# Shift rows, maxima and context loads placed sooner in a four-layer attention kernel

### What does this kernel compute?

```python
def _ada_ln(x, c, W_ss, b_ss):            # a0: both x and the context go through this
    mu = jnp.mean(x, axis=-1, keepdims=True)
    var = jnp.mean((x - mu) ** 2, axis=-1, keepdims=True)
    h = (x - mu) / jnp.sqrt(var + EPS)
    ss = jax.nn.silu(c) @ W_ss + b_ss
    ...
kv = (xkv @ Wkv + bkv).reshape(B, Lkv, 2, nh, dh)
scores = jnp.einsum('bqhd,bkhd->bhqk', q, k) / jnp.sqrt(jnp.float32(dh))
attn = jax.nn.softmax(scores, axis=-1)
out = jnp.einsum('bhqk,bkhd->bqhd', attn, v).reshape(B, Lq, H)
return x_q + (out @ Wp + bp)
...
kv = (context @ kv_w + kv_b)              # c1: the context as it is
...
kv_c = _ln(context) @ W_kvc + b_kvc       # c2: the context normalized again, the same LN over a token
```

### Which lines change?

The maxima of a cross group are spread over 13 tiles and run three tiles ahead of where the group's turn would put them: the last three tiles of a group hold the first steps of the group after the next. The shift rows of a cross group become a piece in MISC, with one wait at tile 11: the first half is copied behind tile 11, the second behind tile 12. ScalarE handles a piece of a cross tile between the tile's two exponentials instead of behind them. The context of the next batch is loaded sooner, the pieces t, k and v stand at earlier slots, d and e are made in strips of 32 columns, the key pieces of c1 have slots of their own, and the statistics of `a0` are kept for all batches (MV) and read again by `c2`. The first two shift steps on VectorE are two reductions.

```diff
-NO_BANK = ["square", "norm", "ctx_scale", "ctx_norm"] + STATS
+SHORT = ["mean", "var", "q", "k0", "k1", "k2", "k3", "d", "e", "y"]
+NO_BANK = ["square", "norm", "ctx_scale", "ctx_norm"] + STATS + ["low%d" % g for g in range(NG)]
 
...
             self.prep = ["mean", "square", "var", "norm", "q"]
             if ctx:
-                self.prep += STATS + ["ctx_scale", "ctx_norm", "t0", "t1", "t2", "t3"]
+                self.prep += (STATS if name == "a0" else []) + ["ctx_scale", "ctx_norm", "t0", "t1", "t2", "t3"]
             self.prep += ["k0", "k1", "k2", "k3", "v0", "v1", "v2", "v3"]
         else:
...
         return [j for j in range(self.nm) if min(j * spread // self.nm, n - 1) == t]
 
+    def early(self, first, end):
+
+        return [j for j in range(self.nm) if first <= j * self.nt // self.nm < end]
+
     def prep_slots(self, host):
...
             if self.cross:
-                at.update({n: 5 + j * 8 // 13 for j, n in enumerate(STATS)})
-                at.update(ctx_scale=12, ctx_norm=12, t0=18, t1=19, k0=20, k1=22, t2=23, t3=24, k2=26, k3=28)
-                at.update(v1=38, v2=40, v3=45)
+                at.update({n: j * 8 // 13 for j, n in enumerate(STATS)})
+                at.update(ctx_scale=8, ctx_norm=8, t0=14, t1=15, k0=16, k1=18, t2=19, t3=20, k2=21, k3=23)
+                at.update(v1=36, v2=40, v3=42)
+                if self.raw:
+                    at.update(k0=10, k1=15, k2=17, k3=19)
         else:
             at = dict(mean=0, square=0, var=1, norm=1, q=2, v0=5)
             if self.cross:
...
+            if ph.cross:
+                for g in range(NG if nxt else NG - 1):
+                    pieces += [(g * ph.nt + ph.nt - 2, "rows", "r%d" % g), (g * ph.nt + ph.nt - 1, "rows", "low%d" % g)]
         self.pieces = sorted(pieces, key=lambda x: x[0])
         self.uses = [(role, n) for _, role, n in self.pieces if n not in NO_BANK]
         self.slots = 1 if ph is None else ph.nt * NG
 
+    def group(self, g):
+
+        return (self.ph, self.b, g) if g < NG else (*self.nxt, g - NG) if self.nxt else None
+
+    def maxima(self, g, t):
...
+
+        ahead, far, nt = self.group(g + 1), self.group(g + 2), self.ph.nt
+        if not self.ph.cross or not ahead or not ahead[0].cross:
+            return [(*ahead, j) for j in ahead[0].maximum_at((t, nt))] if ahead else []
+        if t >= nt - EARLY:
+            p = t - (nt - EARLY)
+            return [(*far, j) for j in far[0].early(p, p + 1)] if far and far[0].cross else []
+        return [(*ahead, j) for j in ahead[0].early(t + EARLY, t + EARLY + 1)]
+
...
+    def maxima_behind(self, g, t):
+
+
+        if self.ph.cross or g < NG - 1 or t < self.ph.nt - 1 or not self.nxt or not self.nxt[0].cross:
+            return []
+        return [(*self.nxt, 1, j) for j in self.nxt[0].early(0, EARLY)]
+
     def owner(self, role):
         return {"post": self.prev, "prep": self.nxt}[role]
...
 
         found = [(r, n) for s, r, n in self.pieces if s == slot]
+        if found and found[0] in [("rows", "r%d" % g) for g in range(NG)]:
+            return [], found
         return found[:1], found[1:]
 
...
+        MV = sb("MV", [128, B, len(CROSS_TILES), 2], f32)
         CL = sb("CL", [128, len(CROSS_TILES)], f32)
...
-            def prepare(el):
+            def load_context(el, used):
+
+                ph, b = el.nxt
+                wait(sp, "misc_full", used)
+                if ph.raw:
+                    sp.dma_start(CT[:, 0:S], ctxT[ds(b, 1)].rearrange("o d s -> (o d) s")).then_inc(
+                        sem("ctx_loaded"), 16)
+                else:
+                    sp.dma_start(CN[:, 0:FULL, :], ctxN[ds(b, 1), 0:FULL * 128, :].rearrange(
+                        "o (p t) d -> (o p) t d", t=FULL)).then_inc(sem("ctx_loaded"), 16)
+                    sp.dma_start(CN[0:LAST, FULL, :], ctxN[ds(b, 1), FULL * 128:S, :].rearrange(
+                        "o p d -> (o p) d")).then_inc(sem("ctx_loaded"), 16)
+
+            prepared = []
+
+            def prepare(el, then=None):
...
-
-                    wait(sp, "misc_full", el.misc)
-                    if ph.raw:
-                        sp.dma_start(CT[:, 0:S], ctxT[ds(b, 1)].rearrange("o d s -> (o d) s")).then_inc(
-                            sem("ctx_loaded"), 16)
-                    else:
-                        sp.dma_start(CN[:, 0:FULL, :], ctxN[ds(b, 1), 0:FULL * 128, :].rearrange(
-                            "o (p t) d -> (o p) t d", t=FULL)).then_inc(sem("ctx_loaded"), 16)
-                        sp.dma_start(CN[0:LAST, FULL, :], ctxN[ds(b, 1), FULL * 128:S, :].rearrange(
-                            "o p d -> (o p) d")).then_inc(sem("ctx_loaded"), 16)
+                prepared.append(el)
+                if ph.cross and (len(prepared) == 1 or not prepared[-2].nxt[0].cross):
+                    load_context(el, el.misc)
                 if el is plan[0].el["before"]:
                     sp.dma_start(X[:, 2 * N:B * N], xT[:, 2 * N:B * N]).then_inc(sem("rest_loaded"), 16)
...
                 for g in range(NG):
+                    if then and then.nxt[0] is ph and g == (NG - 1 if ph.raw else NG - 2):
+                        load_context(then, el.use("prep", "v3" if ph.raw else "t3") + 1)
                     if el.ph is None:
...
@@ -1091,9 +1162,19 @@
 
                 if name in NO_BANK:
                     return
+                use = el.use(role, name)
+                wait(pe, "misc_free", use)
+                if role == "rows":
+                    ph, b, g = el.group(int(name[1]) + 1)
+                    pe.wait_ge(sem("shift_ready"), ph.c.at("shift_ready", b, g + 1))
+                    for half in range(2):
+                        for r in range(4):
+                            last = nc.tensor.matmul(MISC[ROWS_AT[half]:ROWS_AT[half] + 2, r * 128:(r + 1) * 128],
+                                                    NMB[g % 2][:, 4 * half + r, :], IDB[:, :], start=True, stop=True)
+                    last.then_inc(sem("misc_full"), 1)
+                    return
...
-                    pe.wait_ge(sem("rows_done"), at("rows_done", b, 2 * g + half + 1))
+                    use, pair = rows_at[ph.name, b, g]
+                    if use is not None and half:
+                        pe.wait_ge(sem("misc_free"), use + 1)
+                    else:
+                        pe.wait_ge(sem("rows_done"), pair + half + 1)
...
-                elif j == 1:
-                    wait(pe, "rows_done", at("rows_done", b, 2 * g))
-                if j >= 2:
-                    pe.wait_ge(sem("max_done"), at("max_done", b, g * ph.nm + j - 1))
+                elif j == 1 and rows_before(ph, b, g) and rows_before(ph, b, g)[0] is None:
+                    pe.wait_ge(sem("rows_done"), rows_before(ph, b, g)[1] + 2)
+                wait(pe, "max_done", at("max_done", b, g * ph.nm + j - 1))
...
-                    ahead = (ph, b, g + 1) if g + 1 < NG else (*el.nxt, 0) if el.nxt else None
+                    ahead = el.group(g + 1)
                     for t in range(ph.nt):
-                        js = ahead[0].maximum_at((t, ph.nt)) if ahead else []
+                        js = el.maxima(g, t)
...
-                            maximum(*ahead, j, then)
-                        if ahead and t == ph.shift_tile:
+                            maximum(*j, then)
+                        if ahead and not ph.cross and t == ph.shift_tile:
                             shift_rows(*ahead)
                         for piece_ in behind:
-                            piece(el, *piece_)
+                            piece(el, *piece_, then if piece_[1] in SHORT else 128)
+                        for j in el.maxima_behind(g, t):
+                            maximum(*j)
...
@@ -1269,6 +1358,13 @@
             act.wait_ge(sem("weights_loaded"), 16)
 
             def piece(el, role, name):
+                if role == "rows":
+                    g, half = el.group(int(name[-1]) + 1)[2], int(name[:3] == "low")
+                    act.wait_ge(sem("misc_full"), el.use(role, "r" + name[-1]) + 1)
+                    nc.scalar.copy(QP[g][MR:MR + 2, half * 2 * N:(half + 1) * 2 * N],
+                                   MISC[ROWS_AT[half]:ROWS_AT[half] + 2, :]).then_inc(
+                        sem("misc_free" if half else "rows_done"), 1)
+                    return
                 ph, b = el.owner(role)
...
-                    act.wait_ge(sem("stats_done"), at("stats_done", b, 1))
-                    nc.scalar.activation(CL[:, :], MV[:, :, 1], ACT.Ln, bias=w(ph.eps)).then_inc(sem("ctx_log"), 1)
+                    if ph.name == "a0":
+                        act.wait_ge(sem("stats_done"), at("stats_done", b, 1))
+                    nc.scalar.activation(CL[:, :], MV[:, b, :, 1], ACT.Ln, bias=w(ph.eps)).then_inc(sem("ctx_log"), 1)
                     act.wait_ge(sem("ctx_log"), at("ctx_log", b, 1))
...
                     for t in range(ph.nt):
```

(92 more changed lines are left out.)

1 line of the change is left out of this document (removed).

### What did one profiled run look like?

How to read it: one execution, slowest core, us unless ns; L and a number is a source line. 1 busy time by engine, 2 the same in 40 slices (tenths; PEclk the granted TensorE clock), 3 DMA queues, 4 the chain that set the end, 5 groups by cost and what they waited for, 6 DMA issues and landing times.

```text
span 6274.1 us, 225170 instructions
## 1 busy us (share of the span) xinstructions
PE 5577.9 (89%) x99544; PEld 3439.1 (55%) x99544; DVE 4131.0 (66%) x6523; ACT 4303.3 (69%) x8158; POOL 986.0 (16%) x1660
## 2 busy tenths in 40 slices
PE   5999999989878899999999878699999999998998
PEld 3555555555544455565556444355555555555665
DVE  5777777677555677777777355477777777754443
ACT  3777777777766688788887566467777777763333
POOL 3121121121111111111111011111221211200000
PEclk9999999999999999999999899899999999999999
DMA  2222212222112222222222011222222222211110
GB/s 89 83 67 65 85 57 75 73 61 79 42 57 66 86 74 69 75 86 77 77 67 76 11 59 57 70 61 85 69 63 85 67 65 85 65 52 32 46 57 26
DMA packets 230088, 414.17 MB, mean 66 GB/s; under 512 B 23904, under 2 KB 131472, under 8 KB 228624
## 3 DMA queue, kind: packets, MB, share of 16 engines
q1 hardware_dynamic: 229136, 400.04, 21.3%
HBM read 316.81 MB, written 83.14 MB: 64 GB/s over the span
## 4 chain that ended last, share of the span: by engine, by line
PE 63%; ACT 14%; DVE 10%; issue 4%; DMA 4%; POOL 3%; SPq 2%; DVEq 0%; ACTq 0%; POOLq 0%
PE bank L1087 23%; PE pair L1087 15%; PE bank L1195 12%; ACT P L1329 6%; DVE MX L1493 5%; ACT QP L1340 2%; DMA QP<-scr_q 2%; ACT REST L1300 2%; PE bank L700 2%; PE bank L691 1%; PE pair L627 1%; ACT KSF L1299 1%; PE pair L1182 1%; PE bank L1114 1%; DMA scr_ks<-KSF 1%
## 5 line engine op out<-in xcount | busy, mean ns | idle before, releaser
L1329 ACT ACTIVATE P<-bank 128x512 f32<-128x512 f32 (+1 forms) x5504 | 3185.4, 599 | 1080.0 <-PE bank L1087 1003.5
L1493 DVE TENSOR_REDUCE MX<-pair 128x2 f32<-128x802 f32 x3072 | 2927.6, 987 | 1088.5 <-PE pair L1087 1062.3
L1087 PE MATMUL bank<-QP,KP 128*32 128x256 bf16 (+2 forms) x40192 | 2167.9, 275 | 232.9 <-ACT P L1329 177.5
L1087 PE MATMUL pair<-KP,QP 96*32 96x401 bf16 (+2 forms) x25336 | 1801.3, 337 | 144.9 <-DMA QP<-scr_q 108.4
L1087 PEld LDWEIGHTS bank<-QP,KP 128*32 128x32 bf16 (+2 forms) x40192 | 1057.8, 96 | 1326.5 <-ACT P L1329 292.4
L1195 PE MATMUL bank<-P,VA 128*25 128x256 f32 (+1 forms) x22016 | 1739.1, 384 | 19.1 <-issue 18.6
L1087 PEld LDWEIGHTS pair<-KP,QP 96*32 96x32 bf16 (+1 forms) x25336 | 691.6, 97 | 347.3 <-DVE MX L1493 129.9
L1195 PEld LDWEIGHTS bank<-P,VA 128*25 128x25 f32 (+1 forms) x22016 | 625.7, 104 | 205.7 <-issue 76.9
L1497 DVE TENSOR_REDUCE MX<-pair 128x4 f32<-128x1024 f32 x256 | 311.3, 1222 | 332.3 <-PE pair L1087 331.5
L1618 POOL COPY VA<-VN 128x416 f32<-128x416 f32 (+1 forms) x320 | 140.7, 440 | 2360.8 <-PE bank L1195 2283.9
L1340 ACT CAST QP<-pair 2x512 bf16<-2x512 f32 x640 | 339.4, 576 | 144.1 <-PE pair L1182 132.2
(11 more groups left out here) (242 smaller groups left out, 4189.4 us busy)
## 6 DMA issues: line engine op xcount, KB each, us to landing
KP<-scr_k SPq DMA_DIRECT2D x768, 225.1 KB
QP<-scr_q SPq DMA_DIRECT2D x960, 48.0 KB
CN<-ctx_n SPq DMA_DIRECT2D x40, 768.0 KB
scr_k<-KSF SPq DMA_DIRECT2D x48, 600.8 KB, 3.2
scr_k<-KSF SPq DMA_DIRECT2D x48, 600.0 KB, 3.3
CT<-ctx_t SPq DMA_DIRECT2D x24, 800.5 KB, 4.5
KP<-scr_ks SPq DMA_DIRECT2D x128, 144.0 KB
scr_q<-QS SPq DMA_DIRECT2D x80, 192.0 KB, 2.1
```

Of the source, the lines that this page charges most:

```text
L1087: last = nc.tensor.matmul(out[c:c + m, :], lhsT[:, c:c + m], rhs, start=start, stop=stop)
L1329: nc.scalar.activation(P[v % 2][0:kt, half * 2 * N:(half + 1) * 2 * N], SC[half][0:kt, :], ACT.Exp, scale=SCALE).then_inc(sem("probs_full" ...
L1493: nc.vector.tensor_reduce(MX[:, r, c:c + 2], MP[j % 2][:, :].rearrange("p (t k) -> p t k", t=2)[:, :, 0:SPANS[0][1]], AX.X, ALU.max).then_ ...
```

### How long did it take before?

| what | value |
|---|---|
| time, median of 3 runs | 6274.12 us (6273.49 to 6276.48) |
| the profiled execution: its own time, span | 6276.06 us, 6274.1 us |
| TensorE matmul busy | 5577.9 us (89%) |
| TensorE weight load busy | 3439.1 us (55%) |
| VectorE busy | 4131.0 us (66%) |
| ScalarE busy | 4303.3 us (69%) |
| GpSimd busy | 986.0 us (16%) |
| mean granted TensorE clock | 0.975 |
| chain that ended last, by engine | PE 63%, ACT 14%, DVE 10%, issue 4%, DMA 4%, POOL 3%, SPq 2% |

### What was predicted before the run?

TensorE was taken to bound the three cross attentions, with 321 us idle in all; half of it, about 67 + 36 + 57 = 160 us, was taken as gained, giving 6,114 us, range 6,020 to 6,200 us.

### Faster or slower?

The edit saved 2.5% of the run time.

The changed kernel takes 6119.88 us (median, 6116.53 to 6122.4) against 6275.3 us for the kernel before in the same session: ratio 0.9752, 95% interval 0.9735 to 0.9769, 155 us less. The profiled execution has a span of 6114.7 us.

A forecast was written before the change was run, and what follows sets the result against it.

The forecast's parts named there:

- half of TensorE's idle time: In the three cross attentions, half of TensorE's idle 134 + 72 + 115 us taken as gained: about 160 us.
- The statistics are VectorE work off the path: In the third cross attention, dropping the token statistics removes VectorE work off the path; no gain was given for it.
- The wait for the rows goes: At most group boundaries, TensorE's weight loads stop waiting for ScalarE's shift-row copies: 38.4 us over 25 waits, 1.5 us each.
- The lead: In cross groups, shift rows go out two tiles ahead of their use, behind maxima that end three tiles sooner.
- About half of each copy comes back as a wait: Both row copies stay on ScalarE, beside exponentials in tiles about as full as TensorE's; about half of each returns as wait.
- Maxima over 13 tiles fill two tiles: In cross groups, maxima over 13 tiles instead of 11 fill two tiles in which TensorE waited for ScalarE; no separate size.
- The ceiling of 321 us from TensorE's idle time: Over the three cross attentions, removed waits can give at most TensorE's idle time, 321 us; the matmuls stay the same.
- The group length: In the cross attentions, 16 maxima a group, so 22.6, 20.8 and 22.0 us a group, 4,184 us in all.
- The way to slower: Pieces between a cross tile's two exponentials delay the second and TensorE: 0.2 us more over 192 groups, 6,310 us; chance 0.06.

### Why was the prediction right, and where it was not?

**The main cause.** The 155 us come from three things. One set of token statistics is a third: sharing them between the first and the third attention, and nothing else, took the kernel before from 6271.7 to 6224.2 us (47 us), and making them twice again took the changed kernel from 6119.9 to 6175.9 us (56 us). The new places of the maxima and the rows together are 70 us: with both put back the kernel took 6189.9 us. The rows' new place alone, with the maxima in their old one, cost time (6212.5 us). ScalarE's handling of the small pieces between a tile's two exponentials is 27 us: with it put back alone, 6147.2 us. 47 + 70 + 27 = 144 of the 152 us between the medians of those runs. Parts measured in different company need not add up, so the 8 us left are no measure of the rest: the slots, the strips, the sooner context load and the two reductions on VectorE were not tested one by one.

**The total was right, 6,114 us forecast and 6,119.9 us measured, and its terms were not.** The forecast gave the three cross attentions 67, 36 and 57 us: half of TensorE's idle time, a share for which no row stood. From their first group to their last they gained 57, 16 and 85 us, and all else gave 1 us. That the errors nearly cancelled is luck. With the statistics made twice, which the forecast held to cost nothing, all the rest of the change gave 96 us (6271.7 to 6175.9 us) of the 160 forecast.

**"The statistics are VectorE work off the path" failed.** The forecast gave no cost to them; VectorE was busy for about 74% of these stretches. But the statistics of a batch stood in eight successive tiles of one group, two in five of them. There, VectorE went from a statistic (0.28 us) and an aggregation (0.18 us) straight to a maximum (0.96 us), and TensorE waited: the start-to-start times of two tiles, 1.67 and 1.06 us without the statistics, were 2.49 and 2.47 us with them, and with a third tile the loss was 2.6 us in each batch of the third attention.

**"The wait for the rows goes" was half right.** It went from 1.5 us in 25 cases to 0.67 us in 35 in 800 us. The lead was misread: the maxima end one tile sooner than before, at tile 9 instead of 10, not three, and the rows are made at tile 11 in both kernels. Two copies of 0.58 us still stand in ScalarE's queue, where each tile already has two exponentials of 0.60 us and takes 1.21 to 1.22 us. **"About half of each copy comes back as a wait" was mis-sized.** With the maxima in their old place, the rows in the small bank made the kernel 22.6 us slower (6212.5 against 6189.9 us), with two waits of 0.83 us a group where there was one of 1.43; there, more came back than went. In the second attention the three tiles at each of a batch's four group boundaries then took 21.6 us instead of 21.1. In the changed kernel, with the maxima moved as well, they took 20.4 us although each boundary held one maximum more.

**"Maxima over 13 tiles fill two tiles" held in its direction.** A tile with two maxima and no small product takes 1.56 to 1.59 us, with one 1.21 to 1.29, with none 1.06 to 1.10: filling the two empty tiles is not free, but there are fewer tiles of two. Sixteen over 11 tiles make five such tiles, over 13 three. Spread so far, the maxima need some lead, or they would end too late for the rows; with it the rows have maxima beside them. Both moves together are worth the 70 us; what the maxima's move gives with the rows in their old place was not measured. Three tiles of lead is one too many: with two the kernel took 6062.0 us. The tile of two maxima then coincides with the one in which ScalarE copies a row, which is the likely reason and is not tested.

**The ceiling of 321 us from TensorE's idle time was no ceiling.** In eight batches of the second attention the idle time rose from 38.3 to 40.2 us while the batches became 7.9 us shorter. The busy time, a union of overlapping spans, fell 9.8 us with the same products of the attention. The Trainium skill, page "Perfetto Trace Analysis", section "Identifying the Most-Contended Engine", says that matmul busy time is no good measure of how near TensorE is to its bound, because its instructions are pipelined; these windows agree.

**The group length was miscounted.** 283 instructions in 400 us were taken as 16 maxima a group; they include one shift reduction, so 17. That made groups of 22.6, 20.8 and 22.0 us of what are 24.0, 22.1 and 23.4 us, 6% short in the size of the three phases and so of every term.

**The way to slower was, on the whole, a way to faster.** Pieces between the exponentials were feared to delay the second one by more than they give. Putting them back behind it cost 27 us in all. In eight batches of the first and the third attention TensorE's weight loads then waited 19.7 and 14.3 us for ScalarE's copies of the transposes, which they never do in the changed kernel, and the batches were 10.6 and 7.2 us longer. The second attention has no transposes, and there a loss such as feared is seen: its eight batches were 3.8 us shorter with the pieces behind the second exponential.

### What carries over to other kernels?

Work off the busiest engine still sets the pace where it is packed into a few tiles: read the start-to-start time of each tile, not the engine's share of the span. Where a fixed sequence of tiles shares three engines, try the tile that is heavy for one engine on the tile that is heavy for another; here one tile of shift in such a pattern was worth 58 us of 6120. Judge the order of small work on an engine by what waits for its result: handling small pieces between the exponentials was faster in the two attentions with transposes, whose weight loads otherwise waited for ScalarE's copies, and slower in the one without. A removed wait is a gain only if the engine that was waited for has room in that tile; here it had none, and the rows moved alone cost 22.6 us.

### What did the runs show that was not expected?

A copy of only two rows took ScalarE 578 ns, nearly the 597 ns of an exponential over 128 rows with as many columns. In the second and third attention over 90% of the tiles' start-to-start times lie within 0.02 us of the median over ten batches (single ones are off by up to 2.2 us), and a batch of two different kernels agrees as well where they do the same, so changes of 0.3 us in one tile could be read from a single profile. And less lead was faster: 6062.0 us with two tiles, 6119.9 us with three.
